# Order of copies, scores and fillers in a transformer kernel: three edits on one NeuronCore

### What does this kernel compute?

```python
o = (o - mean) * rsqrt(var + BN_EPS) * gamma + beta          # o: b, c, k, l
attn = softmax(einsum('bl,bckl->bck', q, o))                 # "scores" over k = 8
tokens = einsum('bck,bckl->bcl', attn, o)
x = rmsnorm(tokens, attn_norm_w)
x = x * (1.0 + 0.1 * tanh(scale))[:, None, :] + shift[:, None, :]
q, k, v = split(x @ qkv_w.T + qkv_b)                         # 16 heads of 16, rope on q, k
tokens = tokens + masked_attn(q, k, v) @ out_w.T + out_b     # self attention
cq = rmsnorm(tokens, sq_norm_w) @ wq.T + bq
ck, cv = rmsnorm(seq_tokens, s_norm_w) @ (wk.T, wv.T) + ...
update = masked_attn(cq, ck, cv) @ mha_out_w.T + mha_out_b   # cross attention
tokens = tokens + sigmoid(concat([tokens, update]) @ gate_w.T + gate_b) * update
h = rmsnorm(tokens, ffn_norm_w)
g, val = split(h @ gu_w.T + gu_b)                            # 256 -> 2 x 1024
out = tokens + silu(g) * val @ down_w.T + down_b
```

### What does the change do?

1. ScalarE's prologue: the squares and the turned normalised input of element 0 (`first_squares(0)`, `first_norm_T(0)`) come before the five copies of the turned sources, not after. TensorE waits for those copies later, ahead of self attention 0 instead of ahead of its first projection; two fillers there are gone, and four write another bank.
2. TensorE in self attention 1 (`loaded and not rest`) gets ten more `keep_clock` products: two behind the output projection, one each at two places of group 0, three behind the second pair of group 2, one each behind the turned maxima of group 3, the second pair of group 3 and the last values.
3. VectorE in every cross attention but the last: of the eight pairs of score reductions, pair 2 comes before the division of group 2 and pairs 3 and 4 before that of group 3. Before, pair 2 came between the two divisions, and 3 and 4 after the last.

```diff
--- before.py
+++ after.py
@@ -1322,12 +1322,12 @@
                     for tt in range(NT):
                         nc.scalar.activation((QK, QKr, QKc)[m // 2][:, m % 2, tt * L:(tt + 1) * L], src_ahead[m][:, tt, :], ACT.Square, scale=L ** -0.5,
                                              accum_out=ms_ahead[:, m, tt:tt + 1]).then_inc(rstdA_ok, 1)
+                first_squares(0)
+                first_norm_T(0)
                 for m in range(AHEAD):
                     act.wait_ge(srcTA_ps, m + 1)
                     nc.scalar.activation(srcT_ahead[m][:].rearrange("p t c -> p (t c)"), ps[AHEAD_BANKS[m]],
                                          ACT.Copy).then_inc(srcTA_ok, 1)
-                first_squares(0)
-                first_norm_T(0)
                 self_attention(0, tail=False)
                 between_attentions(0, tail=False)
                 cross_attention(0, rest=False)
@@ -1606,6 +1606,15 @@
                             down(f, range(8, 11), FILL, 8)
                         if (where, g) == ("turned", 3) and rest and loaded:
                             down(f, range(11, 12), FILL, 8)
+                        if loaded and not rest:
+                            if where == "maxima":
+                                keep_clock(6, 2)
+                            if (where, g) in (("turned", 0), ("first pair", 0)):
+                                keep_clock(6, 1)
+                            if g in (2, 3) and where == "second pair":
+                                keep_clock(FILL, 3 if g == 2 else 1)
+                            if (where, g) == ("turned", 3) or where == "last values":
+                                keep_clock(FILL, 1)
                         if (where, g) == ("second pair", 3):
                             if rest and loaded:
                                 down(f, range(12, 13), FILL, 8)
@@ -1744,8 +1753,6 @@
                 keep_clock(X_BANK, 7)
                 pe.wait_ge(X1_ok, 1)
                 turn(X_BANK, X, X1T_ps)
-                pe.wait_ge(srcTA_ok, AHEAD)
-                keep_clock(0, 2)
                 pe.wait_ge(X1T_ok, 1)
                 pe.wait_ge(kv_ok, 2)
                 for tt in range(NT):
@@ -1754,7 +1761,8 @@
                 for tt in range(NT):
                     v_ = project(FILL, tt * L, tt, XT, w_qkv, 2 * L, L)
                 v_.then_inc(qkv_ps, 1)
-                keep_clock(0, 4)
+                keep_clock(X_BANK, 4)
+                pe.wait_ge(srcTA_ok, AHEAD)
                 self_attention(0, tail=False, rest=False)
                 between_attentions(0, tail=False)
                 cross_attention(0, rest=False)
@@ -2171,15 +2179,18 @@
                         ahead_out(8)
                     if rest:
                         gated(f, 7, GU_BANKS[7])
-                    scores_of(n + 1, 1)
+                    early = 1
+                    for i in range(1, 2 + early):
+                        scores_of(n + 1, i)
                     divide(b, 1, 2)
-                    scores_of(n + 1, 2)
+                    for i in range(2 + early, 3 + 2 * early):
+                        scores_of(n + 1, i)
                     clear(1)
                     divide(b, 1, 3)
                     if not rest:
                         ahead_out(9)
                     bias_of_update(b)
-                    for i in range(3, 6):
+                    for i in range(3 + 2 * early, 6):
                         scores_of(n + 1, i)
                     if rest and loaded:
                         residual_of_half(f, 0, DOWN_BANK)
```

### What did one profiled run look like?

How to read it: one execution, slowest core, us unless ns; L and a number is a source line. 1 busy time by engine, 2 the same in 40 slices (tenths; PEclk the granted TensorE clock), 3 DMA queues, 4 the chain that set the end, 5 groups by cost and what they waited for, 6 DMA issues and landing times.

```text
span 1634.0 us, 34249 instructions
## 1 busy us (share of the span) xinstructions
PE 1552.0 (95%) x12212; PEld 1096.9 (67%) x12212; DVE 1192.2 (73%) x2885; ACT 856.3 (52%) x1622; POOL 289.7 (18%) x468
## 2 busy tenths in 40 slices
PE   7999998999999999999999999999999999999988
PEld 6677665666676666676666666666666666666666
DVE  6799976776777777776767676777676767777753
ACT  5788864445454545554545454545454454545442
POOL 4678843101010101010101010101010101000000
PEclk9999999998999999999999999999999999999999
DMA  8344433411020202020101010101010102010100
GB/s 282 143 185 190 183 154 126 131 56 58 25 72 17 77 10 77 12 63 11 59 10 55 12 51 16 51 16 51 14 54 6 61 6 61 6 61 6 61 1 13
DMA packets 43242, 103.96 MB, mean 64 GB/s; under 512 B 5248, under 2 KB 22304, under 8 KB 42944
## 3 DMA queue, kind: packets, MB, share of 16 engines
q1 hardware_dynamic: 40672, 96.09, 17.2%
q0 software_dynamic: 2176, 7.22, 1.2%
q10 hardware_dynamic: 352, 0.09, 0.0%
HBM read 61.55 MB, written 41.84 MB: 63 GB/s over the span
## 4 chain that ended last, share of the span: by engine, by line
issue 66%; PE 9%; POOL 5%; DVE 2%; ACT 2%; DMA 0%; POOLq 0%; SPq 0%; ACTq 0%; DVEq 0%
PE bank L1390 2%; PE bank L1370 2%; PE bank L1465 1%; POOL tok2b L1096 1%; POOL tok0b L1049 1%; POOL rstd L1084 1%; ACT Pt L1179 1%; PE bank L1363 0%; PE bank L1485 0%; DMA rope_sin<-in_t_sin 0%; PE bank L1445 0%; POOL mse L1042 0%; DVE QS L1937 0%; PE bank L1385 0%; POOL rstd L1044 0%
## 5 line engine op out<-in xcount | busy, mean ns | idle before, releaser
L1179 ACT ACTIVATE Pt<-bank 128x1024 f32<-128x1024 f32 x256 | 262.1, 1024 | 233.0 <-PE bank L1390 233.0
L1390 PE MATMUL bank<-QKT 32*128 32x256 f32 x2048 | 293.9, 404 | 25.0 <-ACT Pt L1179 3.7
L1390 PEld LDWEIGHTS bank<-QKT 32*128 32x128 f32 x2048 | 177.1, 186 | 145.7 <-ACT Pt L1179 68.1
L1385 PE MATMUL bank<-QKT 32*128 32x256 f32 x2048 | 271.1, 402 | 2.7 <-ACT QKT L1167 2.7
L1465 PE MATMUL bank<-X3T,w_gu 128*128 128x256 f32 x1024 | 252.6, 386 | 0.8 <-ACT X3T L1232 0.7
L1465 PEld LDWEIGHTS bank<-X3T,w_gu 128*128 128x128 f32 x1024 | 187.5, 192 | 29.0 <-DVE VP L1895 4.6
L1937 DVE TENSOR_REDUCE QS<-bank 128x4 f32<-128x1024 f32 x128 | 155.1, 1223 | 57.6 <-PE bank L1385 56.0
L1937 DVE TENSOR_REDUCE QX<-bank 128x4 f32<-128x1024 f32 x128 | 153.8, 1221 | 45.4 <-PE bank L1385 44.6
L1385 PEld LDWEIGHTS bank<-QKT 32*128 32x128 f32 x2048 | 166.1, 185 | 15.9 <-issue 7.6
L1084 POOL TENSOR_TENSOR rstd<-mse,mhalf 128x1 f32<-128x1 f32 x32 | 18.9, 607 | 878.9 <-DVE mse L2011 878.9
L1172 ACT ACTIVATE QKT<-bank 128x256 f32<-128x256 f32 x128 | 49.1, 384 | 226.8 <-PE bank L1413 226.8
(11 more groups left out here) (310 smaller groups left out, 2741.9 us busy)
## 6 DMA issues: line engine op xcount, KB each, us to landing
o<-stored SPq DMA_DIRECT2D x68, 512.0 KB, 3.3
stored<-o SPq DMA_DIRECT2D x64, 512.0 KB, 2.6
src<-in_fside SPq DMA_DIRECT2D x17, 256.0 KB, 2.7
X<-in_x SPq DMA_DIRECT2D x16, 256.0 KB, 6.3
images<-hid SPq DMA_DIRECT2D x5, 799.0 KB, 4.4
out_dram<-res SPq DMA_DIRECT2D x15, 256.0 KB, 2.2
KX<-images SPq DMA_DIRECT2D x5, 512.0 KB, 3.5
qrow<-in_cond SPq DMA_DIRECT2D x17, 128.0 KB, 3.3
```

The source lines that it names most:

```text
L1179: nc.scalar.activation(Pt[:, g % 2, 2 * pair:2 * pair + 2].rearrange("p j t c -> p (j t c)"), psum[:, 4 * 512:6 * 512], ACT.Exp).then_inc( ...
L1385: return nc.tensor.matmul(ps[j][:, qt * C:(qt + 1) * C], QKT[j * HP:(j + 1) * HP, g, qt * P:(qt + 1) * P], QKT[j * HP:(j + 1) * HP, g, C:2 ...
L1390: return nc.tensor.matmul(ps[4 + j % 2][:, kt * C:(kt + 1) * C], QKT[j * HP:(j + 1) * HP, g, C + kt * P:C + (kt + 1) * P], QKT[j * HP:(j + ...
```

### How long did it take before?

| | |
|---|---|
| measured, median of 3 | 1631.78 us |
| profiled execution, its own time | 1635.79 us |
| its span; mean granted TensorE clock | 1634.0 us; 0.987 |
| busy: TensorE, VectorE, ScalarE, GpSimd | 95%, 73%, 52%, 18% |
| granted clock 250-255 us; 265-270; 270-275 | 0.66; 0.73; 0.93 |
| granted clock 355-360; 360-365; 365-370 us | 0.94; 0.50; 0.88 |
| granted clock 375-380; 380-385; 385-390; 390-395 us | 0.99; 0.50; 0.50; 0.99 |
| turning of maxima, group 0 and group 1, a late self attention | 1019.77 us, 1025.46 us |
| turning of maxima of group 3 and of the last values, self attention 0 | 300.63 us, 308.48 us |
| the same two in self attention 1 | 378.71 us, 389.13 us |
| one score reduction of VectorE, spacing of starts | 0.345 us |

### Did it help?

Run time stayed within half a per cent, down by 0.32%.

| | before | after |
|---|---|---|
| median | 1631.85 us | 1625.89 us |
| lowest and highest of 20 executions | 1624.16, 1635.42 us | 1622.41, 1629.05 us |
| ratio, with its 95% interval | | 0.9968 [0.9958, 0.9979] |
| profiled execution, its own time; span | 1635.79 us; 1634.0 us | 1629.05 us; 1627.2 us |
| mean granted clock of that execution | 0.987 | 0.992 |

The kernel is 6.0 us faster by the medians, 5.2 us by the ratio (3.4 to 6.9 by its interval) and 6.8 us by the two profiled spans. The sum of the prediction was 7.6 us.

A forecast was written before the change was run, and what follows sets the result against it. The prediction took TensorE to bound the steady part. Its terms, 1.4 + 2.3 + 2.6 + 0.3 + 1.0 = 7.6 us, took 1631.8 us to 1624.2 us, with a range of 1620.5 to 1629.0 us.

The forecast's parts named there:

- The late cross attentions give nothing: Steady cross attentions: TensorE bounds them, one more pair (0.69 us) fits before each division, divisions stay put; no gain.
- The feared slip of the divisions: Cross attentions: moved reductions delay divisions, 0.7 us in each of 15, 10.5 us, 1634.7 us; slower by over 0.2%: chance 0.04.
- The maxima of element 1 come 1.4 us earlier: Self attention 1, after cross attention 0: two pairs less before the first maxima, for which TensorE idled 2.49 us; 1.4 us.
- Both stretches at half clock go, 5.2 us: Self attention 1: with both gaps filled TensorE stays at full level; 2.3 us, 2.6 us and about 0.3 us.
- the stretch behind the second gap: Self attention 1, after the 1.05 us gap: 10.42 us against 7.85 us in self attention 0; 2.6 us gained.
- The turns behind it: Self attention 1, behind the second stretch at half clock: about 0.3 us gained.
- The prologue brings 1.0 us: Prologue: five copies (2.4 us) leave the path to the first norm, but GpSimd is busy; only 1.0 us comes through.
- a clock term: Self attention 1: gain from TensorE staying at full level, 2.3 and 2.6 us, plus 0.3 us in the turns.

### Why the prediction held, and where its terms were off

The main cause of the 6.0 us is TensorE's clock in self attention 1, the self attention of the second batch element, which has no feed-forward work beside it: TensorE runs it at 2.4 GHz where before part of it ran at 1.2 GHz. A wait there that is 1.4 us shorter gives the rest. In the profiled execution of the kernel before, TensorE stood idle for 2.49 and 1.05 us and fell to the half level of 1.2 GHz behind both gaps. From its first scores to the first feed-forward product it took 37.54 us, and in the kernel after, at 2.4 GHz throughout, 30.06 us. With the ten fillers of that attention alone (products whose result nobody reads), which make no wait for VectorE shorter, the same stretch took 31.44 us and the kernel 1627.14 us beside 1630.15 (ratio 0.9979 [0.9964, 0.9993]). The mean granted clock rose with them from 0.9926 to 0.9948, which over 1630 us makes 3.6 us, as an estimate; the ratio makes it 3.4 us. So of the 7.48 us of that profile, 6.1 are the clock (37.54 - 31.44) and 1.4 the shorter wait (31.44 - 30.06).

The clock can be kept in either of two ways, and they don't add up. With the moved reductions alone, which cut the first gap to 1.11 us and fill nothing, the stretch took 29.99 us in both profiles and the kernel 1627.45 us beside 1630.15 (ratio 0.9976 [0.9959, 0.9992], 3.9 us). With fillers and moved reductions together the ratio was 0.9974 [0.996, 0.9988], 4.2 us, where the sum of the two would be 7.3.

**The late cross attentions give nothing: right.** The moved reductions took idle time of VectorE (1.30 to 0.61 us and 2.23 to 1.54 us before the divisions), the divisions stayed 3.58 us apart, and the room turned into a longer wait for the residual (4.17 to 5.56 us). From the first feed-forward product behind self attention 1 to one and the same division of the last self attention, a stretch with 14 of the 15 changed cross attentions, five profiles with the old order took 1145.06 to 1145.24 us and five with the new one 1145.07 to 1145.22 us. So the order is worth less than 0.2 us in the 14 together. The feared slip of the divisions, with 1634.7 us, did not come about.

**The maxima of element 1 come 1.4 us earlier: right.** With the score reductions moved alone they were turned 4.20 us behind the first scores instead of 5.58.

**Both stretches at half clock go, 5.2 us: the mechanism right, its size right for neither one execution nor the mean.** In the profiled execution it was 6.1 us; the stretch behind the second gap alone brought 3.4 us (10.42 to 6.99) where I had 2.6, since I measured it against self attention 0, where it took 7.85 us. The turns behind it brought 0.5 us (2.13 to 1.65) where I had 0.3. But the fall does not come every time in full. A second profile of the unchanged kernel had the same gaps of 2.50 and 1.05 us, no fall behind the second, and 32.32 us for the stretch, so only 0.9 us of clock to win. The step that failed is that I took the half clock of one execution for that of all. The mean of what the clock gives lies between: over 54 executions the granted clock of the kernel before was 0.9924 on the mean, and over 20 that of the kernel after 0.9947. That difference of 0.0023 over 1630 us is 3.7 us, as an estimate, and with the 1.4 us it makes 5.1 us, near the measured 5.2 by the ratio and 6.0 by the medians. It is a number of the whole kernel: how the 3.7 us divide between this attention and other stretches was not measured. With five fillers in the first gap and nothing else changed the kernel took 1629.59 us beside 1631.75 (ratio 0.999 [0.9976, 1.0004]), which does not part it from no gain.

The Trainium skill's page "TensorE: Matmul & The Clock Gate", section "What's actually happening", says that the activity is watched in a window that runs free of the kernel's start, and that the point at which the same kernel comes up to the full level therefore varies from run to run. The two profiles of the unchanged kernel (37.54 and 32.32 us with the same gaps) show a like variation in the falls behind a gap.

**The prologue brings 1.0 us: the shorter wait came, the gain was not seen.** Taking ScalarE's five copies off the path to element 0's input gave what was forecast and no more, as GpSimd's norm of the sources ended last: the turned input came 4.49 us behind the last square instead of 5.49. But the edit also took two fillers from between that input and the projection, where TensorE now stood idle 1.34 us, behind a gap of 2.65 us. The projection took 8.34 us at half clock, where it had been 6.50 us in the first profile of before and takes 5.40 us at the full level. In the two profiles with the edit as it is, the way from the last square to the turned heads was 16.39 and 15.56 us; in seven without it, 15.07 to 16.27 us, five of them 15.1. So instead of 1.0 us less it was about 0.6 us more by those means (15.98 against 15.40), which rest on two profiles against seven. With five more fillers ahead of the turned input the same way took 14.12 us in one profile, with the projection at the full level behind the same 1.34 us, and the kernel 1624.12 us (ratio to before 0.9954 [0.9938, 0.997], beside 0.9968 [0.9958, 0.9979] without them). The failed step is that I counted the wait taken away and not the clock behind the gap that was left, in a row that already showed half clock there (0.73 from 265 to 270 us). The edit alone took 1631.22 us beside 1630.15, ratio 0.9998 [0.9984, 1.0012], an interval that holds both a gain of 1.0 us and a loss. That the projection's clock takes the 1.0 us back is what the profiles suggest; the times don't show it, and which of the two gaps lets the level fall stays open.

**The sum** of 7.6 us against the measured 6.0 was off by the prologue's term (1.0 forecast, none found, though the times don't rule it out) and by a clock term that fits one execution at a low mean clock better than the mean of all. The range and the direction held.

### What carries over to other kernels?

Where TensorE bounds a kernel, price a gap by what it does behind itself as well as by its length: here gaps of 2.5 and 1.05 us could cost another 6.1 us, and fillers without any wait shortened won that back, as did a shorter first gap without any filler. Read the granted clock of more than one execution before putting a number on it, since the same gaps cost 6.1 us in one and 0.9 us in the next. To see an effect smaller than that scatter, compare two fixed instructions between which the clock stays full: 1145 us of this kernel repeat to 0.2 us, while executions of the kernel before took from 1624.51 to 1637.42 us. And when an edit takes a wait off a path, look at which fillers it takes along: here a prologue shortened by 1.0 us was followed in both its profiles by a projection partly or wholly at half clock, and the gain was not seen.

### What did the runs show of the hardware?

- A gap of 2.5 us in TensorE's work was followed by half clock in all three profiles that have it, for a short time in one (0.66 over 5 us). A gap of 1.05 us was followed by half clock in two profiled executions (granted clock 0.50 behind it) and not in four others. In those two it came some 20 us behind a gap of 2.5 us that had also been followed by it, at 0.50 over 5 us. Gaps of 1.34, 1.11 and 1.58 us kept the full level at times. What decides it was not settled.
- The times of one kernel go with its mean granted clock: among 19 executions of the kernel before, that at 0.989 took 1636.33 us and that at 0.996 took 1625.89 us. A difference of 0.007 over 1630 us is 11.4 us, as an estimate, and the times differ by 10.4 us.
- The rest of the kernel, from the first feed-forward product behind self attention 1 to the end, differed by 4.2 us between kernels whose instructions there are the same (1240.3 us with the first edit alone and 1244.5 us with the fillers alone). All of it lies in the last 100 us, where the granted clock falls in every profile, but not equally. These are the windows from a division of the last self attention to the end of the span, of those two kernels in this order; the clock is the third number from the end of a row:

```profile
1534.98:1630.20 95.22, 82.71 (x546) 62.19 (x545) 44.65 (x110) 37.99 (x76) 8.08 (x10) 0.98 0.05 17
1527.95:1627.40 99.45, 86.97 (x546) 65.06 (x545) 44.64 (x110) 37.97 (x76) 8.08 (x10) 0.93 0.05 16
```

In the ten profiles this last stretch took 95.2 us at 0.98, 96.6 to 96.7 at 0.96, 97.5 to 97.7 at 0.95 and 99.5 at 0.93. None of the three edits touches it, so some 4 us of the scatter between profiles come from the end of the kernel.
